# A patch embedding moved ahead of the last third of a convolution, and the VectorE step that reads that third moved five steps later

## The chip, the core and the metric

The kernel runs on one core of one Trainium2 chip. The metric is the device time of one execution in microseconds; it is given as the median of several runs. A profile is one more execution, taken by the hardware profiler.

## The reference, cut to what matters

```python
h = patch_embed(x)                     # 32 images, 16x16 patches, 256 tokens of 192 along a Hilbert curve
h = concat([h, txt], axis=1)           # plus 77 text tokens: 333 tokens an image
h = h + sdconv(layernorm(h))           # attention by a dynamic convolution of width 9, 12 heads
h = h + moe(layernorm(h))              # 8 experts, top 2, hidden 512

def sdconv(q):
    key  = pointwise(depthwise9(q)) + pw_b
    w    = softmax((key * q) @ ak_w + ak_b)        # 9 weights for each token and head
    v    = q @ pt_w.T + pt_b
    return sum(w[k] * shift(v, k) for k in range(9))
```

The mixture routes each token to its two best experts, with a capacity for each expert.

## The kernel before, in words

The kernel has two phases. The second is the mixture: tiles of 256 routed rows go through the experts' weights. The first phase, in which the change lies, works on 16 pairs of images (p = 0 to 15) in 8 iterations of two pairs (it = 0 to 7, p = 2 it). At the same time it carries a group of four images (g = it - 1) through the windowed sum on VectorE, and an older group (h = it - 2) through the second layer norm and the routing. GpSimd scatters the routed rows of a still older group (it - 3) to memory.

Every engine has its own list of instructions, written out by hand and executed in order; semaphores tie the lists together. The order is fixed by the source alone.

For one pair TensorE does these things. `patch(p)` (L1157, 48 fp32 matmuls in two halves, semaphore `h_ready`) embeds the patches into `bankH`. `transposes(p)` (L1169, nine, three for each third) turns the normalised rows; the first two thirds go to two banks, and the last third waits until ScalarE has emptied one. `conv(p, t)` (L1183, 27 matmuls) makes third t of the key (`key_ready`); its last nine wait for VectorE's `low_tiles(p)` (L752). `values(p, c)` (L1196, L1201) makes the values and `scores(p, c)` (L1215) the attention scores, one block c after the other, since ScalarE has to empty `bankN` in between. `logits` is a generator whose steps (L1231, L1245, L1247) are put between the matmuls of `conv(p + 1, 1)` and `conv(p + 1, 2)` for it > 1. `counts_before(h)` (L1256, L1257) closes an iteration.

ScalarE does, in this order at the end of an iteration: `values_out(p + 1, 2)` (L574), `normalise(p + 2)` (L554, nine instructions), `tiles_out(p + 2)` (L565, L566, after each third of the transposes), for it > 1 `gate_exponential(h)` (L627, waits for `gap_ready`), and `scores_out(p + 1)` (L584, L586, three blocks, `kern_evac`).

VectorE does `patches_out(p)` (L733, reads `bankH`), `attend(p, t)` (L743, reads the key of third t and gives `ca_done`, for which `scores` waits), `low_tiles(p)` (L752), `softmax_top(g)` (L772 to L776) and `softmax_end(g)` (L782 to L786) on the window's scores, and `top_two(h)` (L840 to L869), in which L863 gives `gap_ready`. Between these, `part(n)` takes the next n steps of the windowed sum: a step is one multiplication (L792), one addition (L810), or the statistics of a finished slice (L827, L834).

SyncE issues the stores and loads. `store(p + 1)` waits for the third `kern_evac` of the pair, and `load_window(it, 1)` waits until that store has landed. `softmax_top` of the next iteration waits for this load:

```python
sp.wait_ge(kern_evac, 3 * p + 3)          # store(p)
sp.wait_ge(row_stored[u], 64 * (g + 1))   # load_window(g, u)
dve.wait_ge(vk_loaded[g % 2], loads(g, 3))  # softmax_top(g)
```

GpSimd does the small arithmetic of both layer norms (L421 to L427) and, for it > 2, two runs of indirect scatters, `scatter(it - 3, 0)` with seven and `scatter(it - 3, 1)` with fifteen (L139).

Of the kernel before, what the change touches and what calls it, by code (L numbers as in the profile page):

```python
# [36 lines left out]
NPAIR = B // 2  # L37
# [24 lines left out]
def build(nc, x, txt, wpatch, tokb, dw, pw, pwb, akA, akB, akb, ptA, ptB, ptb, wg, wgpair, W1, W2,  # L62
# [19 lines left out]
    with top:  # L82
# [63 lines left out]
        with st:  # L146
# [148 lines left out]
            def last(p):  # L295
                return p == NPAIR - 1
# [419 lines left out]
            def _(dve):  # L716
# [11 lines left out]
                def patches_out(p):  # L728
                    u = p % 2
                    wait(dve, row_stored[u], 64 * (p // 2))  # L730
                    for c in range(2):
                        dve.wait_ge(h_ready, 2 * p + c + 1)
                        V.tensor_tensor(rowb[u][:, c, :, D:2 * D],  # L733
                                        bankH[c][:, 0:2 * D].rearrange("p (m d) -> p m d", m=2),
                                        tokb_sb[:, :].rearrange("p (m d) -> p m d", m=2), ALU.add)\
                            .then_inc(h_in_rows, 1)

                def attend(p, t):

                    u = p % 2  # L740
                    dve.wait_ge(key_ready, 3 * p + t + 1)
                    wait(dve, kern_ready, 3 * p - 3)
                    V.scalar_tensor_tensor(ca[u][:, t, :], bankK[(u + t) % 2][:, 0:L],  # L743
                                           pwb_sb[:, t // 2:t // 2 + 1], ca[u][:, t, :],
                                           ALU.add, ALU.mult).then_inc(ca_done, 1)
# [22 lines left out]
                def softmax_top(g):  # L768
                    own = kb[g % 2]
                    dve.wait_ge(vk_loaded[g % 2], loads(g, 3))  # L770
                    kbf = own[:, :, :].rearrange("p (r h) k -> p r (h k)", h=H)
                    a = done(V.tensor_tensor(kbf, kbf, akb_sb[:, :].unsqueeze(1).to_broadcast([128, R, H * K]), ALU.add))  # L772
                    after(a)
                    a = done(V.tensor_reduce(kmax[:, :], own[:, :, :], AX.X, ALU.max))
                    after(a)
                    V.tensor_tensor(own[:, :, :], own[:, :, :], kmax[:, :].unsqueeze(2).to_broadcast([128, R * H, K]),  # L776
                                    ALU.subtract).then_inc(sc_ready, 1)
# [94 lines left out]
                def offsets(g):  # L872

                    dve.wait_ge(pre_ready, g + 1)
                    done(V.tensor_tensor(off[:, :], bankN[:, CN:CN + 16], base[:, :], ALU.add))
                    a = done(V.tensor_tensor(base[:, :], base[:, :], bankN[:, CN + 16:CN + 32], ALU.add))
                    after(a)
                    dve.sem_inc(pre_read, 1)
# [186 lines left out]
                def part(n):  # L1065

                    while n and next(sums, False):
                        n -= 1
# [3 lines left out]
                for it in range(NG):  # L1072
                    p, g, h = 2 * it, it - 1, it - 2
                    attend(p, 0)
                    if it:
                        patches_out(p + 1)
                    if it > 2:
                        offsets(h - 1)
                        places(h - 1)
                    if it > 1:  # L1080
                        part(2)
                    attend(p, 1)
                    if it:
                        softmax_top(g)
                    attend(p, 2)
                    if it > 1:
                        part(9)
                        low_tiles(p + 1)
                        part(5)
                    if it:  # L1090
                        softmax_end(g)
                        weighted[0] = it
                    if it < 2:
                        low_tiles(p + 1)
                    if it == 1:
                        part(12)
                    attend(p + 1, 0)
                    if not last(p + 1):
                        patches_out(p + 2)
                    part(6)  # L1100
                    attend(p + 1, 1)
                    part(8)
                    attend(p + 1, 2)
                    if it > 1:
                        top_two(h)
                    part(6 if it > 1 else 10)
                    if not last(p + 1):
                        low_tiles(p + 2)
                    part(3 if it > 1 else 5)
# [37 lines left out]
            def _(pe):  # L1147
                T_ = nc.tensor

                def patch(p):  # L1150
                    u = p % 2
                    pe.wait_ge(x_loaded[u], 16 * (p // 2 + 1))
                    for c in range(2):
                        wait(pe, h_in_rows, 2 * p + c - 1)
                        for m in range(2):
                            for kc in range(KC):
                                mm = T_.matmul(bankH[c][:, m * D:(m + 1) * D],  # L1157
                                               xb[u][:, m, kc * TI + c * 128:kc * TI + c * 128 + 128],
                                               wp_sb[:, kc, :], start=(kc == 0), stop=(kc == KC - 1))
                        mm.then_inc(h_ready, 1)  # L1160
# [12 lines left out]
                def conv(p, t, beside=None, at=()):  # L1173

                    u = p % 2
                    pe.wait_ge(qT_done, 3 * p + t + 1)
                    wait(pe, ca_done, 3 * p + t - 1)
                    n = 0
                    for part_, half in ((0, 0), (1, 0), (0, 1)):
                        if half:  # L1180
                            pe.wait_ge(low_done, p + 1)
                        for k in range(K):
                            mm = T_.matmul(bankK[(u + t) % 2][:, 0:L], conv_w[:, t // 2, part_, k, :],  # L1183
                                           qT[u][:, half, t, k:k + L], start=(n == 0), stop=(n == 3 * K - 1))
                            if n == 3 * K - 1:
                                mm.then_inc(key_ready, 1)
                            if n in at:
                                next(beside)
                            n += 1

                def values(p, c):
                    u = p % 2
                    pe.wait_ge(qT_done, 3 * p + 3)
                    wait(pe, v_evac, 3 * p + c)
                    T, lo = CT[c], PAD + 128 * c
                    T_.matmul(bankV[0:T, 0:2 * D], pick[:, 0:T], bias16[:, :], start=True, stop=False)  # L1196
                    for half, parts in ((0, (0, 1)), (1, (0,))):
                        for t, cols, ws in ((0, slice(0, D), slice(0, D)), (1, slice(D, 2 * D), slice(0, D)),
                                            (2, slice(0, 2 * D), slice(D, 3 * D))):
                            for part_ in parts:  # L1200
                                mm = T_.matmul(bankV[0:T, cols], qT[u][:, half, t, lo:lo + T], pt16[:, part_, ws],  # L1201
                                               start=False, stop=(half == 1 and t == 2))
                    mm.then_inc(v_ready, 1)
# [64 lines left out]
                for it in range(NG):  # L1268
                    p, h = 2 * it, it - 2
                    router = logits(h, p + 1) if it > 1 else None  # L1270
                    for t in range(3):
                        conv(p, t)
                        values(p, t)
                    if p + 2 < NPAIR:
                        patch(p + 2)
                    transposes(p + 1)
                    for c in range(3):
                        scores(p, c)
                    conv(p + 1, 0)
                    values(p + 1, 0)  # L1280
                    conv(p + 1, 1, router, (4, 13, 22) if it > 1 else ())
                    values(p + 1, 1)
                    conv(p + 1, 2, router, (8, 14, 20, 26) if it > 1 else ())
                    values(p + 1, 2)
                    if p + 3 < NPAIR:
                        patch(p + 3)
                    if not last(p + 1):
                        transposes(p + 2)
                    for c in range(3):
                        scores(p + 1, c)  # L1290
                    if it > 1:
                        counts_before(h)
# [356 lines left out]
```

## Time and profile before

| | us |
|---|---|
| median of 3 runs | 1398.53 |
| lowest and highest | 1397.36, 1398.77 |
| span of the profiled execution | 1437.1 |

The span reaches from the first to the last instruction of the profiled execution; no other time of that execution is listed, and what lies around the span would only add to it. In the profile, PE is TensorE's matmuls, PEld its weight loads, DVE VectorE, ACT ScalarE, POOL GpSimd, and SP SyncE. The starts of matmuls are recorded and their ends are modelled. "remote" as the end of a wait means that the profile finds no instruction whose recorded end fits it. A row of a timeline merges neighbouring instructions of one kind; the number in brackets is the idle time of the engine before them and what ended it. Where an iteration begins is read from the first matmul of `conv(p, 0)`.

### The profile page before, as it was taken

What the parts mean: (1) busy time and instruction counts of PE and PEld (TensorE: products, weight loads), DVE (VectorE), ACT (ScalarE), POOL (GpSimd) and SP (SyncE); (2) the same over time, 40 slices, a digit from 0 to 9 for tenths busy, and PEclk for the clock granted to TensorE, in tenths of its full rate; (3) what the DMA queues carried; (4) which work ended last, traced back from release to release, by engine and by line L of the source; (5) the groups of instructions that cost most, each with busy time, mean ns of one, the idle gap of its engine ahead of it and who ended that gap; (6) DMA issues with size and microseconds to landing.
All of it is one profiled execution on the core that took longest, in us unless ns stands there. A gap on an engine that the chain in (4) does not pass through costs nothing. (4 is left out here: it accounts for less than half of the span.)

```text
span 1437.1 us, 32220 instructions
## 1 busy us (share of the span) xinstructions
PE 1152.1 (80%) x9280; PEld 959.0 (67%) x9281; DVE 990.7 (69%) x2207; ACT 571.0 (40%) x1685; POOL 672.5 (47%) x534
## 2 busy tenths in 40 slices
PE   5898796886779698675363089999999999999995
PEld 4676575665557576554233068888888888888995
DVE  5117938996979969699997367666666666666663
ACT  2433354544425354252124045444444444444442
POOL 1000220663655546375677626455545455454554
PEclk9899797997979889785685589999999999999998
DMA  9069994655626555454912174544444444444442
GB/s 312 7 171 323 329 320 136 177 162 130 187 91 187 132 153 133 108 141 123 308 45 65 54 138 57 64 63 51 61 64 53 61 63 56 59 59 58 65 63 29
DMA packets 210933, 174.42 MB, mean 121 GB/s; under 512 B 118233, under 2 KB 194439, under 8 KB 210849
## 3 DMA queue, kind: packets, MB, share of 16 engines
q1 hardware_dynamic: 166592, 114.66, 32.6%
q0 software_dynamic: 34000, 33.80, 14.4%
q10 hardware_dynamic: 10256, 24.88, 4.7%
q8 instruction: 47, 0.77, 0.2%
q14 instruction: 38, 0.30, 0.1%
HBM read 69.39 MB, written 87.89 MB: 109 GB/s over the span
## 5 line engine op out<-in xcount | busy, mean ns | idle before, releaser
L1421 POOL DMA_INDIRECT out<-yb,meta x175 | 287.6, 1644 | 302.0 <-DMA out<-yb,meta 173.7
L139 POOL DMA_INDIRECT expert_inputs<-slot_rows,slots x176 | 223.1, 1268 | 68.5 <-issue 59.1
L1448 ACT ACTIVATE silu<-bankG 128x256 f32<-128x256 f32 (+1 forms) x368 | 137.1, 373 | 295.6 <-PE bankG L1530 292.6
L1490 DVE TENSOR_TENSOR hidden<-silu,bankU 128x256 f32<-128x256 f32 (+1 forms) x368 | 150.0, 408 | 132.6 <-PE bankU L1530 84.0
L1183 PE MATMUL bankK<-normedT,conv_w 128*128 128x333 f16 x1296 | 229.9, 337 | 10.9 <-DVE normedT L752 5.6
L1183 PEld LDWEIGHTS bankK<-normedT,conv_w 128*128 128x128 f16 x1296 | 139.1, 110 | 82.5 <-DVE normedT L752 6.6
L810 DVE TENSOR_TENSOR hidden_group<-hidden_group,prod 128x960 f32<-128x960 f32 (+1 forms) x135 | 175.4, 1299 | 0.5
L792 DVE TENSOR_TENSOR prod<-window_values,kb 128x960 f32<-128x960 f32 (+1 forms) x135 | 173.4, 1291 | 3.4
L1543 PE MATMUL bankY<-expert_weights,hidden_high 128*128 x700 | 172.4, 246 | 0.9
L1544 PE MATMUL bankY<-expert_weights,hidden_high 128*128 x700 | 172.7, 247 | 0.0
L1545 PE MATMUL bankY<-expert_weights,hidden_low 128*128 x700 | 172.2, 246 | 0.0
L1444 ACT CAST hidden_high<-hidden 128x256 f16<-128x256 f32 (+1 forms) x368 | 142.9, 388 | 52.0 <-DVE hidden L1490 50.0
L1484 DVE TENSOR_TENSOR hidden_low<-hidden,hidden_high 128x256 f16<-128x256 f32 (+1 forms) x368 | 150.3, 408 | 13.4 <-ACT hidden_high L1444 1.5
L1526 PE MATMUL bankG<-xeT,expert_weights 128*128 128x256 f16 (+1 forms) x368 | 99.1, 269 | 59.4 <-DMA xeT<-expert_inputs 50.2
L421 POOL TENSOR_TENSOR tmp<-variance,pool_constants 128x6 f32<-128x6 f32 x16 | 8.4, 524 | 279.7 <-ACT normed L535 279.7
L1157 PE MATMUL bankH<-wp_sb,patches 128*128 128x192 f32 x768 | 129.6, 330 | 10.4 <-DMA tokb_sb<-in_tokb 10.4
L1157 PEld LDWEIGHTS bankH<-wp_sb,patches 128*128 128x128 f32 x768 | 127.4, 193 | 10.1 <-DMA tokb_sb<-in_tokb 10.1
L1465 DVE TENSOR_SCALAR yb<-bankY,slot_weight 128x192 f32<-128x192 f32 x175 | 65.3, 413 | 65.8 <-PE bankY L1545 65.8
L1526 PE MATMUL bankU<-xeT,expert_weights 128*128 128x256 f16 (+1 forms) x368 | 99.1, 269 | 0.1
L1529 PE MATMUL bankG<-xeT,expert_weights 128*128 128x256 f16 (+1 forms) x368 | 98.8, 269 | 0.0
L1528 PE MATMUL bankG<-xeT,expert_weights 128*128 128x256 f16 (+1 forms) x368 | 98.8, 268 | 0.0
L1530 PE MATMUL bankG<-xeT,expert_weights 128*128 128x256 f16 (+1 forms) x368 | 98.7, 268 | 0.0
(202 smaller groups left out, 2445.2 us busy)
## 6 DMA issues: line engine op xcount, KB each, us to landing
patches<-in_x SPq DMA_DIRECT2D x16, 1536.0 KB, 9.0
expert_inputs<-slot_rows ACTq DMA_DIRECT2D x6, 3430.0 KB, 20.1
token_rows<-rowbuf SPq DMA_DIRECT2D x32, 492.0 KB
window_values<-token_rows SPq DMA_DIRECT2D x32, 264.0 KB
hidden_group<-token_rows SPq DMA_DIRECT2D x32, 264.0 KB
window_values<-token_rows SPq DMA_DIRECT2D x32, 192.0 KB
kb<-token_rows SPq DMA_DIRECT2D x32, 148.5 KB
token_rows<-rowbuf SPq DMA_DIRECT2D x32, 148.0 KB
```

The costliest lines, as they stand in the source:

```text
L139: nc.gpsimd.indirect_dma_start(out=xslots[:, :], out_offset=bass.IndirectOffsetOnAxis(ap=idx[g % 2][:, k, r:r + 1], axis=0), in_=xrow[g % ...
L792: return V.tensor_tensor(to[:, 0:(hi - lo) * D].rearrange("p (a d) -> p a d", d=IPG), vx[g % 2][:, (lo + k) * D:(hi + k) * D].rearrange("p ...
L810: added[k] = done(V.tensor_tensor(acc, acc, prod[k % 2][:, 0:(hi - lo) * D], ALU.add))
L1157: mm = T_.matmul(bankH[c][:, m * D:(m + 1) * D], xb[u][:, m, kc * TI + c * 128:kc * TI + c * 128 + 128], wp_sb[:, kc, :], start=(kc == 0), ...
L1183: mm = T_.matmul(bankK[(u + t) % 2][:, 0:L], conv_w[:, t // 2, part_, k, :], qT[u][:, half, t, k:k + L], start=(n == 0), stop=(n == 3 * K ...
L1421: nc.gpsimd.indirect_dma_start(out=out[:, :], out_offset=bass.IndirectOffsetOnAxis(ap=to, axis=0), in_=yb[v][:, c, :] if real else yb[v][0 ...
L1484: V.tensor_tensor(hl[v][:, j, 0:s], hf[j % 2][:, 0:s], hh[v][:, j, 0:s], ALU.subtract)\
L1490: V.tensor_tensor(hf[j % 2][:, 0:s], sg[j % 2][:, 0:s], bankU[j][:, 0:s], ALU.mult)\
L1526: T_.matmul(o, w(0, lo), high, start=True, stop=False)
L1543: T_.matmul(o, hh[v][:, j, cs], w(0, j), start=(j == 0), stop=False)
L1544: T_.matmul(o, hh[v][:, j, cs], w(1, j), start=False, stop=False)
L1545: mm = T_.matmul(o, hl[v][:, j, cs], w(0, j), start=False, stop=(j == NJ - 1))
```

## The change

TensorE takes `patch(p + 3)` ahead of `conv(p + 1, 2)` instead of after `values(p + 1, 2)`. This holds in every iteration that has a pair p + 3, so in iterations 0 to 6. In iterations 2 to 6 VectorE does 13 steps of the windowed sum instead of 8 ahead of `attend(p + 1, 2)`, and one instead of six after `top_two(h)`; the number of steps of an iteration stays as it was. No instruction is added or removed, and no other engine's list is touched.

```diff
@@ VectorE
                     attend(p + 1, 1)
-                    part(8)
+                    late = 5 if it > 1 and p + 3 < NPAIR else 0
+                    part(8 + late)
                     attend(p + 1, 2)
                     if it > 1:
                         top_two(h)
-                    part(6 if it > 1 else 10)
+                    part(6 - late if it > 1 else 10)
                     if not last(p + 1):
                         low_tiles(p + 2)
@@ TensorE
                     values(p + 1, 1)
+                    if p + 3 < NPAIR:
+                        patch(p + 3)
                     conv(p + 1, 2, router, (8, 14, 20, 26) if it > 1 else ())
                     values(p + 1, 2)
-                    if p + 3 < NPAIR:
-                        patch(p + 3)
                     if not last(p + 1):
                         transposes(p + 2)
```

## Rows read from the trace of the kernel before

**Rows 1.** The page: its first line, the span.
```profile
span 1437.1 us, 32220 instructions
```

**Rows 2.** Iteration 6: length, busy us of PE, PEld, DVE, ACT, POOL, clock, DMA share, GB/s.
```profile
511.25:596.99 85.74, 66.63 (x431) 53.71 (x432) 72.47 (x114) 36.83 (x117) 47.22 (x43) 0.86 0.48 131
```

**Rows 3.** TensorE's timeline, iteration 6 (start, us, engine, line, operation, count, idle before).
```profile
561.38 1.44 PE L1183 MATMUL bankK<-normedT,conv_w 128*128 128x333 f16 x9
...
564.30 0.55 PE L1231 MATMUL bankT<-identity,group_normed 128*128 128x128 f32 x3 [1.49 <-ACT group_normed L596]
...
571.40 7.96 PE L1157 MATMUL bankH<-wp_sb,patches 128*128 128x192 f32 x48
...
579.20 0.74 PE L1169 MATMUL bankT<-identity,normed 128*128 128x128 f32 x6
...
589.74 0.82 PE L1169 MATMUL bankT<-identity,normed 128*128 128x128 f32 x3 [9.79 <-ACT conv_attn L566]
```

**Rows 4.** ScalarE's timeline, same stretch of iteration 6.
```profile
571.60 0.49 ACT L574 ACTIVATE rowbuf<-bankV 77x384 f32<-77x384 f32 x1 [2.70 <-PE bankV L1201]
...
571.99 3.56 ACT L554 ACTIVATE normed<-rowbuf,rstd 128x192 f32<-128x192 f32 x9
...
588.91 0.44 ACT L565 CAST normedT<-bankT 128x333 f16<-128x333 f32 x1 [13.36 <-remote]
```

**Rows 5.** The waits: engine and line, waited for, total us, times, longest.
```profile
ACT normedT L565 <- remote: 52.2, 4, 13.4
```

**Rows 6.** GpSimd's timeline, iteration 6: first and last of fifteen scatters.
```profile
566.50 1.97 POOL L139 DMA_INDIRECT expert_inputs<-slot_rows,slots  x1 [0.17 <-issue]
...
585.98 0.98 POOL L139 DMA_INDIRECT expert_inputs<-slot_rows,slots  x1 [0.30 <-issue]
```

**Rows 7.** TensorE's timeline, end of iteration 2, where GpSimd scatters nothing.
```profile
239.36 7.96 PE L1157 MATMUL bankH<-wp_sb,patches 128*128 128x192 f32 x48
...
247.16 0.74 PE L1169 MATMUL bankT<-identity,normed 128*128 128x128 f32 x6
...
254.76 3.40 PE L1183 MATMUL bankK<-normedT,conv_w 128*128 128x333 f16 x14
```

**Rows 8.** ScalarE's timeline, same stretch of iteration 2.
```profile
247.64 0.44 ACT L565 CAST normedT<-bankT 128x333 f16<-128x333 f32 x1 [4.14 <-PE bankT L1169]
...
249.68 0.22 ACT L627 ACTIVATE ex<-gap 128x11 f32<-128x11 f32 x1
...
253.55 0.22 ACT L586 ACTIVATE rowbuf<-bankN 77x72 f32<-77x72 f32 x1
```

**Rows 9.** VectorE's timeline, end of iteration 5 and iteration 6.
```profile
505.66 1.20 DVE L752 TENSOR_TENSOR normedT<-conv_attn,normedT 128x999 f16<-128x999 f32 x1 [3.02 <-ACT conv_attn L566]
...
517.98 0.56 DVE L743 SCALAR_TENSOR_TENSOR conv_attn<-bankK,pwb_sb,conv_attn 128x333 f32<-128x333 f32 x1 [7.79 <-PE bankK L1183]
...
526.56 1.40 DVE L772 TENSOR_TENSOR kb<-kb,akb_sb 128x1188 f32<-128x1188 f32 x1 [0.22 <-DMA window_values<-token_rows]
...
574.18 0.56 DVE L743 SCALAR_TENSOR_TENSOR conv_attn<-bankK,pwb_sb,conv_attn 128x333 f32<-128x333 f32 x1
...
578.21 0.16 DVE L863 TENSOR_TENSOR gap<-m 128x11 f32<-128x11 f32 x1
...
579.44 1.33 DVE L810 TENSOR_TENSOR hidden_group<-hidden_group,prod 128x1152 f32<-128x1152 f32 x1
...
587.21 1.13 DVE L792 TENSOR_TENSOR prod<-window_values,kb 128x960 f32<-128x960 f32 x1
```

**Rows 10.** VectorE's timeline, end of iteration 2 and start of iteration 3.
```profile
240.18 0.56 DVE L743 SCALAR_TENSOR_TENSOR conv_attn<-bankK,pwb_sb,conv_attn 128x333 f32<-128x333 f32 x1
...
270.13 1.40 DVE L772 TENSOR_TENSOR kb<-kb,akb_sb 128x1188 f32<-128x1188 f32 x1 [1.32 <-DMA window_values<-token_rows]
```

**Rows 11.** VectorE's timeline, end of iteration 0.
```profile
96.72 1.20 DVE L752 TENSOR_TENSOR normedT<-conv_attn,normedT 128x999 f16<-128x999 f32 x1 [10.85 <-ACT conv_attn L566]
```

**Rows 12.** VectorE's timeline, iteration 1.
```profile
143.30 1.02 DVE L733 TENSOR_TENSOR rowbuf<-bankH,tokb_sb 128x384 f32<-128x384 f32 x2 [1.23 <-DMA token_rows<-rowbuf]
```

## The prediction

> **What bounds the kernel now.** I read five views in this order: the page, for the span [rows 1]; the busy time of one iteration [rows 2]; the timelines of the four engines over that iteration's end [rows 3, 4, 6, 9]; the waits [rows 5]; and the same places in iterations 2, 0 and 1, where something is missing or different [rows 7, 8, 10 to 12].
>
> Iteration 6 lasts 85.74 us, and VectorE, the busiest engine, works 72.47 us of them [rows 2]. The reader should ask what stretches 72 to 86. The place is the end of the iteration. TensorE's records of `patch(p + 3)` start at 571.40 and those of the first two thirds of `transposes(p + 2)` end at 579.94 [rows 3]. ScalarE's only open condition for its copy is that semaphore, yet it starts at 588.91, after 13.36 us of idling that the profile puts down to "remote" [rows 4]. TensorE then waits 9.79 us for that copy [rows 3]. At the same place of iteration 5 VectorE waits 3.02 us for it and 7.79 for the next convolution [rows 9]. GpSimd's fifteen scatters run from 566.50 to 586.96 [rows 6]: the copy starts 2 us after the last of them. Four waits of this kind make 52.2 us [rows 5]. In iteration 2, which has no such scatters, the same copy follows its transposes at once, at 247.64 after 247.16 [rows 7, 8]. So in this profile something holds back TensorE's report of finished work while the scatters run. From the start of the patch to the next `conv(p, 0)` it takes 15.40 us in iteration 2 (239.36 to 254.76) [rows 7] and 25.59 us in iteration 6 (571.40 [rows 3] to the iteration's end at 596.99 [rows 2]): a hold costs 10.2 us, four cost 41 us.
>
> The span is 1437.1 us [rows 1], the median of the runs 1398.53. The runs without a profiler are 38.6 us shorter, although what lies around a span can only add. The four holds are the one block of this size that I find, and 41 is near 38.6. I therefore take it that the timed runs have no holds, or only short ones, and make the sum against the median, with iteration 2's end as the model of an end without a hold. The Trainium skill, Runtime: NRT & Kernel Launch, under The ~15µs preamble/postamble breakdown, puts a profile's total about 6.2 us above the reported time; by that figure 32.4 us would be left for the holds, 8.1 each, so 2.1 us of each would survive in the timed runs, and by it the sum below would be about 8 us smaller, 1416.
>
> What then bounds an iteration from 3 on? Two chains of nearly one length, both from one `softmax_top` to the next, which I call S (526.56 in iteration 6) [rows 9].
>
> The first is VectorE's own work: it is at `low_tiles(p + 2)` at 588.34 (the multiplication of 587.21 and its 1.13 us) [rows 9]. The work from there to the next S is read one iteration earlier: `low_tiles` at 505.66, S at 526.56, and in between 7.79 and 0.22 us of waiting, so 12.9 us of work [rows 9]. Without a wait VectorE would be at the next S at 601.2.
>
> The second goes through memory: scores, their copy by ScalarE, store, window load, S. In iteration 2 the third copy ends at 253.77 [rows 8] and S starts at 270.13, released by the load [rows 10]: a leg of 16.36 us. Without a hold, the third copy of iteration 6 ends as long after the patch's start as in iteration 2, 253.77 - 239.36 = 14.41 us, so at 585.81; the next S is at 602.17, a period of 75.6 us. The two chains differ by a microsecond, the one through memory ends last, and nothing of VectorE's 72.47 us is changed by a reordering. So whatever delays the copy of the scores now moves S one for one.
>
> **The change, part by part.**
>
> *The patch goes first.* It needs its input and `patches_out(p + 2)`, both long there in iterations 2 to 6. It starts at 561.38 instead of the convolution and covers the 1.49 us that `logits` waited for ScalarE [rows 3]. The 48 matmuls take 7.80 us (571.40 to 579.20) [rows 3], so `conv(p + 1, 2)` starts at 569.18, and with its values ends 10.02 - 1.49 = 8.53 us later, at 577.7 instead of 571.4.
>
> *What loses its cover.* Before, ScalarE took the last values and normalised pair p + 2 behind the patch: 571.60 to 575.55, 3.95 us [rows 4], done before TensorE asked at 579.2. Now nothing lies between. The values are done at 577.7, copy and normalising end at 577.9 + 3.95 = 581.9, and the transposes start there, 2.7 us later than 579.2. TensorE idles 4.1 us. Priced alone this would be 2.7 us an iteration.
>
> *The later attend.* Five steps (579.44 to 587.21) go ahead of it: 7.77 us [rows 9]. It starts at 581.95 instead of 574.18; the key, ready by 577, does not hold it. VectorE loses nothing by itself. But `top_two`, and with it `gap_ready`, moves by the same 7.77: from 578.37 (578.21 and 0.16) [rows 9] to 586.14. ScalarE has `gate_exponential` ahead of `scores_out(p + 1)`, so all three score copies queue behind that wait. Before, `gap_ready` was there 3 us early. Now the exponential starts at 586.14, and the third copy ends 4.09 us later (249.68 to 253.77) [rows 8], at 590.23. The scores on TensorE wait for these copies, `counts_before` and the next `conv(p + 2, 0)` behind them.
>
> So the third copy ends at 590.23 instead of 585.81: 4.4 us, which contains the 2.7 above. With the leg of 16.36 us, S falls at 606.6, a period of 80.0 us. VectorE waits there. Iterations 3 to 6: 4 x 4.4 = 17.6 us. Bounds: if the leg is 3 us shorter without the profiler, VectorE's own chain sets the old S at 601.2 and the new one is at 603.6, 2.4 us each, 9.6; if the scores run at the lower clock after TensorE's new idle time, about 0.7 us more each, 20.4.
>
> *Iteration 2.* Here the exponential was ready to run at 249.68 [rows 8]. Its new `gap_ready` is 240.18 [rows 10] + 7.77 + 4.19 (574.18 to 578.37) [rows 9] = 252.14: 2.5 us, and S of iteration 3 was already waiting for the load [rows 10].
>
> *Iteration 0.* VectorE has no windowed sums yet and idles 10.85 us for ScalarE's copy of the transposes [rows 11], so TensorE and ScalarE set the pace. Patch and convolution together take as long as before, then the uncovered 3.95 us and a hand-over of 0.2 follow: 4.1 us.
>
> *Iteration 1.* VectorE's patch copy waits for a store [rows 12], and the moved patch waits for this copy; the end is paced by stores too. Between 0 (memory hides it) and iteration 0's 4.1 I take half, 2.0, since rows of both kinds are there.
>
> The sum: 17.6 + 2.5 + 4.1 + 2.0 = 26.2 us, so 1398.5 + 26.2 = 1424.7 us. Its own range goes from 9.6 + 2.5 + 4.1 + 0 = 16 (1415) to 20.4 + 2.5 + 4.1 + 4.1 = 31 (1430).
>
> **The rivals.**
>
> *The holds are in the timed runs too, and the moved patch escapes them.* The patch would end at 569.2, when two or three of fifteen scatters are out [rows 6], and its semaphore would not be caught. Then a period of 85.7 [rows 2] turns into 80.0: 4 x 5.7 = 22.8 us gained against 8.6 lost in iterations 0 to 2, 14 us net: 1384. It decides from a hold of more than 4.4 + 8.6/4 = 6.6 us in the timed runs. For it: the hold is plain in the profile, and it may be real. Against: 38.6 us would then have to be found elsewhere.
>
> *The holds are real and follow the patch.* Scatters still run until 586.96, and what TensorE reports behind the patch, the key and the values, could be held until about 588.9: the attend would come 7.0 us after 581.95. Then nothing is gained and some 7 us an iteration are lost on top of the early 8.6: about 1435. Iteration 6's own last values, reported at 571.60 five microseconds into the scatters [rows 4], speak against it.
>
> *No change.* VectorE's work is the same, and if the window load had slack, nothing would show. The leg would have to be under 601.2 - 590.2 = 11 us instead of 16.36, and iterations 0 to 2 hidden by stores: 1398 to 1401. The Trainium skill, Perfetto Trace Analysis, Identifying Performance Opportunities, says that a kernel improves mainly through its most contended engine; by that rule a change that leaves VectorE's work alone does nothing, the result of this rival. The 1.32 us wait of [rows 10] speaks against it here.
>
> **How the numbers follow.** My forecast has 0.72; holds that are real and escaped 0.17; no change 0.06; holds that follow 0.05. About 0.2% (2.8 us) is what a measurement of this kernel can tell from none. Slower 0.77, same 0.06, faster 0.17. The range leaves out the faster case and the far end: from 1395, no change, to 1432.
>
> **What would show it.** In the profile after: ScalarE's L554 of pair p + 2 right after L574, and transposes some 4 us after the last values; L627 directly behind L863, no longer behind the tiles; the wait of L772 for the window load at 3 to 5 us in iterations 4 to 7; periods from S to S near 80 us. If the profile's hold goes with the moved patch, the row "remote" is gone and the span comes within some 5 us of the timed median, at about 1425. The prediction is wrong if the holds are part of the timed runs, if L627 does not wait, or if L772 finds its load there.

## The result and the profile after

Before: 1397.94 us (median of 4 runs). After: 1435.56 us (median of 4, 1430.54 to 1438.54). The ratio is 1.0263, with a 95% interval of 1.0235 to 1.029: 37.6 us slower. The forecast was slower, 1424.7, with a range up to 1432. The direction is right; the size lies outside the range.

The span of the profiled execution is 1436.5 us, against 1437.1 [rows 1]. The two profiles side by side would say that nothing changed. The runs say otherwise, because the profiled execution of before was not like the timed ones (first experiment).

TensorE's timeline after, end of iteration 6 (start, us, engine, line; lines behind L1102 are one higher than before):

```profile
561.64 7.96 PE L1158 MATMUL bankH<-wp_sb,patches 128*128 128x192 f32 x48
569.45 1.44 PE L1184 MATMUL bankK<-normedT,conv_w 128*128 128x333 f16 x9
...
581.97 1.38 PE L1170 MATMUL bankT<-identity,normed 128*128 128x128 f32 x6 [4.04 <-ACT normed L554]
583.65 0.82 PE L1170 MATMUL bankT<-identity,normed 128*128 128x128 f32 x3 [0.31 <-ACT conv_attn L566]
584.26 1.05 PE L1216 MATMUL bankN<-akA_sb,conv_attn 128*128 128x72 f32 x4
```

ScalarE's and then VectorE's, the same stretch:

```profile
578.36 3.56 ACT L554 ACTIVATE normed<-rowbuf,rstd 128x192 f32<-128x192 f32 x9
582.82 0.44 ACT L565 CAST normedT<-bankT 128x333 f16<-128x333 f32 x1 [0.91 <-PE bankT L1170]
...
586.35 0.21 ACT L627 ACTIVATE ex<-gap 128x11 f32<-128x11 f32 x1 [1.06 <-DVE gap L863]
...
590.37 0.22 ACT L586 ACTIVATE rowbuf<-bankN 77x72 f32<-77x72 f32 x1
```

```profile
582.21 0.53 DVE L743 SCALAR_TENSOR_TENSOR conv_attn<-bankK,pwb_sb,conv_attn 128x333 f32<-128x333 f32 x1
582.66 0.24 DVE L840 COPY lg<-bankN 128x88 f32<-128x88 f32 x1
586.14 0.16 DVE L863 TENSOR_TENSOR gap<-m 128x11 f32<-128x11 f32 x1
...
597.58 0.57 DVE L743 SCALAR_TENSOR_TENSOR conv_attn<-bankK,pwb_sb,conv_attn 128x333 f32<-128x333 f32 x1 [4.16 <-PE bankK L1184]
...
606.90 1.40 DVE L772 TENSOR_TENSOR kb<-kb,akb_sb 128x1188 f32<-128x1188 f32 x1 [0.97 <-DMA window_values<-token_rows]
```

These times can be laid beside those of the prediction, because iteration 6 happens to begin at nearly the same moment in both profiles (S at 526.85 here, 526.56 there): the holds had cost the profile before about what the change cost this one. The reader sees three things. The patch stands first and the convolution starts behind it without the 1.49 us of [rows 3]. TensorE idles 4.04 us for `normalise(p + 2)`, which nothing covers any more (seven of the nine waits below; the other two, one at the start and one in iteration 7, stand in the kernel before as well). And the first transposes take 1.38 us where they took 0.74 [rows 3]. This is the number that the forecast did not have. It could have been read from the kernel before: in iteration 7 of its profile, at 620.34, six transposes behind a wait of 5.73 us for L554 take 1.37 us. Windows show what goes with it; the columns are length, busy time of five engines, granted clock, DMA share, GB/s. After, over the transposes and scores of iterations 0 and 6:

```profile
98.30:106.30 8.00, 6.45 (x30) 5.53 (x31) 1.20 (x1) 3.46 (x12) 0.00 (x0) 0.50 0.01 2
581.90:590.80 8.90, 6.09 (x28) 5.26 (x28) 8.36 (x27) 3.79 (x15) 3.96 (x5) 0.50 0.16 54
```

Before (the profile of the first experiment), the same two places:

```profile
92.80:98.50 5.70, 3.92 (x32) 3.21 (x31) 1.20 (x1) 3.28 (x12) 0.00 (x0) 0.95 0.00 0
544.70:551.20 6.50, 4.13 (x29) 3.42 (x27) 6.29 (x9) 3.43 (x14) 4.98 (x6) 0.79 0.18 63
```

Behind its 4 us of idling TensorE runs this stretch at a granted clock of 0.50, the lower of its two levels (1.2 GHz); without the idling at 0.95 and 0.79. The stretch takes 8.0 instead of 5.7 us, and 8.9 instead of 6.5, of which 1.26 is a wait of the scores for their copy behind the exponential.

The waits of after that answer to [rows 5] (engine, line, what it waited for, total us, times, longest):

```profile
PE bankT L1170 <- ACT normed L554: 42.4, 9, 7.7
ACT ex L627 <- DVE gap L863: 20.6, 5, 10.5
DVE kb L772 <- DMA window_values<-token_rows: 16.2, 6, 7.9
PE bankH L1158 <- DVE rowbuf L733: 3.7, 1, 3.7
```

The row "remote" of [rows 5] is gone. The first row reads as below in the kernel before (profile of the first experiment). Its two waits, 7.7 and 5.7 us, come back as 7.7 and 6.5; the seven of 4.03 or 4.04 us, 28.2 us together, are the change's:

```profile
PE bankT L1169 <- ACT normed L554: 13.4, 2, 7.7
```

The second and third rows did not grow: in that profile of the kernel before the exponential waits 20.3 us and the window load is waited for 16.3 us. In iterations 3 to 6 the exponential waits for `gap_ready` only in 5 and 6 (0.62 and 1.06 us), and the S that follows each of these iterations waits 0.62, 1.60, 0 and 0.97 us for its load. VectorE waits earlier, in `attend`, for the key of the next pair: 6.02, 4.95, 4.64 and 4.16 us there, the last of them in the timeline above. The last row is new. In iteration 1 the moved patch waits for VectorE's patch copy, and its 48 matmuls, 7.96 us long in iteration 6, take 10.95, at a granted clock of 0.73 over this stretch.

### The profile page after: what moved, and what is told of

Read it like the earlier page. It is cut to its first block and busy times, and to the rows that moved or that the text cites. A ratio compares the mean times of both kernels' runs of the same rounds, so it can differ in the third digit from the quotient of the medians.

```text
span 1436.5 us, 32220 instructions
## 1 busy us (share of the span) xinstructions
PE 1170.0 (81%) x9280; PEld 974.7 (68%) x9281; DVE 987.5 (69%) x2207; ACT 571.1 (40%) x1685; POOL 675.5 (47%) x534
## 5 line engine op out<-in xcount | busy, mean ns | idle before, releaser
L139 POOL DMA_INDIRECT expert_inputs<-slot_rows,slots x176 | 219.8, 1249 | 73.9 <-issue 59.3
L1445 ACT CAST hidden_high<-hidden 128x256 f16<-128x256 f32 (+1 forms) x368 | 142.9, 388 | 52.5 <-DVE hidden L1491 51.5
L1485 DVE TENSOR_TENSOR hidden_low<-hidden,hidden_high 128x256 f16<-128x256 f32 (+1 forms) x368 | 150.1, 408 | 13.5 <-ACT hidden_high L1445 1.3
L1158 PE MATMUL bankH<-wp_sb,patches 128*128 128x192 f32 x768 | 136.6, 341 | 14.0 <-DMA tokb_sb<-in_tokb 10.3
L1527 PE MATMUL bankG<-xeT,expert_weights 128*128 128x256 f16 (+1 forms) x368 | 99.3, 270 | 58.8 <-DMA xeT<-expert_inputs 49.8
L1158 PEld LDWEIGHTS bankH<-wp_sb,patches 128*128 128x128 f32 x768 | 134.7, 202 | 14.0 <-DMA tokb_sb<-in_tokb 10.0
L1527 PE MATMUL bankU<-xeT,expert_weights 128*128 128x256 f16 (+1 forms) x368 | 99.2, 270 | 0.1
L1531 PE MATMUL bankG<-xeT,expert_weights 128*128 128x256 f16 (+1 forms) x368 | 98.8, 269 | 0.0
L1531 PE MATMUL bankU<-xeT,expert_weights 128*128 128x256 f16 (+1 forms) x368 | 98.8, 269 | 0.0
L1530 PE MATMUL bankG<-xeT,expert_weights 128*128 128x256 f16 (+1 forms) x368 | 98.8, 269 | 0.0
```

The costliest lines, as they stand in the source:

```text
L139: nc.gpsimd.indirect_dma_start(out=xslots[:, :], out_offset=bass.IndirectOffsetOnAxis(ap=idx[g % 2][:, k, r:r + 1], axis=0), in_=xrow[g % ...
L1158: mm = T_.matmul(bankH[c][:, m * D:(m + 1) * D], xb[u][:, m, kc * TI + c * 128:kc * TI + c * 128 + 128], wp_sb[:, kc, :], start=(kc == 0), ...
L1527: T_.matmul(o, w(0, lo), high, start=True, stop=False)
L1530: T_.matmul(o, w(0, F1 + lo), both, start=False, stop=False)
L1531: T_.matmul(o, w(1, F1 + lo), both, start=False, stop=True).then_inc(ready, 1)
```

## The experiments

The short diffs stand against the kernel after, unless said otherwise. Most comparisons below are by the starts of L772, the first step of `softmax_top`, in each profile. "it 0" is its first start; "it 1" and "it 2" are the next two distances, which contain the ends of these iterations; "it 3-6" is the mean of the next four, the tail the last. In us, with the median and its difference from the kernel before, measured beside it:

```
kernel                     it 0   it 1  it 2  it 3-6  tail   median  to before
before, again (E1)         113.7  75.5  77.9  75.2    87.7   1396.7   -0.9
after                      121.8  80.9  83.2  80.2    88.1   1435.6  +37.6
E2 patch alone             122.1  78.2  84.3  79.5    88.1   1429.9  +32.3
E3 late attend alone       114.7  75.6  81.9  79.8    88.1   1417.8  +20.2
E4 gate behind scores      121.4  80.6  85.1  80.2    89.4   1435.4  +37.2
E5 patch in it 0, 1 only   121.8  80.7  78.3  75.2    87.7   1407.4   +9.8
E6 normalise first         114.0  79.3  83.2  79.9    88.1   1423.7  +25.5
E7 both moves              115.3  77.6  79.3  77.9    89.4   1411.7  +13.5
E8 idle time filled        119.3  78.2  80.8  79.2    88.2   1425.4  +27.3
E9 patch, normalise first  115.4  77.7  80.9  78.3    87.7   1415.1  +17.5
E10 before, both moves     115.5  75.4  79.3  75.2    88.9   1398.9   +1.4
E11 logits read early      115.2  77.4  83.3  78.6    89.5   1417.6  +20.0
E13 late three             115.6  77.7  79.7  75.8    88.1   1403.4   +5.8
```

A start or a distance of one profile can stand 2 to 3 us off by itself: kernels with the same work there have 113.7 to 115.5 in it 0 (E1, E3, E10), and 78.2 to 80.9 in it 1 (E2, E5, after).

**E1, the kernel before once more.** No edit.

> The kernel before, unchanged, profiled once more. Theory: the holds at the end of iterations 3 to 6 belong to the one profiled execution shown of before; the timed runs have none. Then the time is 1398 and, if this profile is taken in an undisturbed execution, its span is 2 us below the time (1396), softmax_top follows softmax_top after 75 us in iterations 3 to 7, and the copy of the transposes starts within 1 us of them. Rival: the holds are in every execution and 1437 is what the profiler sees of it; then the waits of 13 us are there again and the span is again some 39 us above the time.

Measured: 1396.65 us, ratio 0.9994 (0.9985 to 1.0004), and its own profiled execution has a span of 1393.4 us at a time of 1395.38. ScalarE's copy behind the transposes of iteration 6, and GpSimd's first and last scatter there:

```profile
545.28 0.44 ACT L565 CAST normedT<-bankT 128x333 f16<-128x333 f32 x1 [4.14 <-PE bankT L1169]
```

```profile
531.49 1.97 POOL L139 DMA_INDIRECT expert_inputs<-slot_rows,slots  x1 [0.17 <-issue]
550.96 0.97 POOL L139 DMA_INDIRECT expert_inputs<-slot_rows,slots  x1 [0.30 <-issue]
```

The copy follows its transposes (544.79) while the scatters run. There is no hold. The periods of iterations 3 to 6 are 75.2, where the prediction had worked out 75.6 for an iteration without one. So the holds of [rows 4, 5] belonged to one profiled execution and the time lies without them, as the prediction took it. The Trainium skill, Runtime: NRT & Kernel Launch, under The ~15µs preamble/postamble breakdown, puts the profile's total 6.2 us above the reported time. The prediction applied that to the span; here the time lies 2.0 us above the span (1395.38 and 1393.4; after 1438.54 and 1436.5), so the measurement decides, and the 32.4 us that the prediction worked out from the 6.2 fall.

**E2, the patch alone.** VectorE as before.

```diff
-                    late = 5 if it > 1 and p + 3 < NPAIR else 0
+                    late = 0
```

> TensorE's half of the change alone: the patch goes first, VectorE's attend stays behind eight steps. Theory of the prediction: the normalising on ScalarE is uncovered (2.7 us an iteration in 2 to 6), the attend waits some 3 us for its key, gap_ready is there before ScalarE asks for it, and iterations 0 and 1 cost the 12 us that the profile of the change shows: about 1398 + 13.5 + 12 = 1424. Rival: the place of the attend costs nothing, all comes from the patch: the time of the whole change, 1435.

Measured: 1429.91, ratio 1.0241 (1.0218 to 1.0265). The patch alone costs 32.3 of the 37.6 us. That is 6 us more than the sum of the expectation, which had 2.7 us for each of iterations 2 to 6; in this profile each of 3 to 6 is 4.3 us longer than before (79.5 and 75.2). VectorE does wait for the key, 1.7 to 3.1 us in these iterations.

**E3, the late attend alone.** The patch at its old place.

```diff
-                    if p + 3 < NPAIR:
-                        patch(p + 3)
                     conv(p + 1, 2, router, (8, 14, 20, 26) if it > 1 else ())
                     values(p + 1, 2)
+                    if p + 3 < NPAIR:
+                        patch(p + 3)
```

> VectorE's half alone: the attend five steps later in iterations 2 to 6, the patch at its old place behind the values. Theory: gap_ready comes 7.8 us later, the exponential of the gate holds ScalarE's copies of the scores by 4.4 us in iterations 3 to 6 and by 2.5 in iteration 2: 1398 + 20 = 1418. Rival: the price of the change is TensorE's lost cover alone; then this is 1398.

Measured: 1417.75, ratio 1.0151 (1.0123 to 1.0179), as the theory had it. The exponential waits for `gap_ready` 2.47 us in iteration 2 and 3.64, 4.25, 3.65 and 3.66 us in 3 to 6, which is the queue of the prediction. In iteration 6:

```profile
570.50 0.21 ACT L627 ACTIVATE ex<-gap 128x11 f32<-128x11 f32 x1 [3.66 <-DVE gap L863]
```

32.3 and 20.2 add up to 52.5, and both together cost 37.6: the two delays lie side by side in iterations 2 to 6, and each hides most of the other. With the patch moved too, this wait is gone from iterations 2 to 4 and 0.62 and 1.06 us in 5 and 6.

**E5, the patch in iterations 0 and 1 only**, with late = 0 as in E2.

```diff
+                    if it < 2:
+                        patch(p + 3)
                     conv(p + 1, 2, router, (8, 14, 20, 26) if it > 1 else ())
                     values(p + 1, 2)
+                    if it > 1 and p + 3 < NPAIR:
+                        patch(p + 3)
```

> The patch goes first in iterations 0 and 1 alone, all else as before. From the profile of the change (softmax_top of iteration 2 comes 12.2 us later than before): 1398 + 12 = 1410. By the terms of the prediction, 4.1 and 2.0: 1404. If the stores of iterations 1 and 2 hide it: 1398.

Measured: 1407.4, ratio 1.0067 (1.0046 to 1.0088): 9.8 us where the prediction had 4.1 + 2.0 = 6.1. The expected 1410 rested on the profile after, and it is near.

**E8, TensorE's idle time filled.** The whole change, and 24 further matmuls into a bank that the transposes overwrite.

```diff
                     if not last(p + 1):
+                        for k in range(24):
+                            T_.matmul(bankT[p % 2][:, 0:L], conv_w[:, 1, 0, k % K, :],
+                                      qT[(p + 1) % 2][:, 0, 2, k % K:k % K + L], start=True, stop=True)
                         transposes(p + 2)
```

> The whole change, and 24 further matmuls on TensorE (3.6 us, into a bank that the transposes overwrite) ahead of transposes(p + 2), where it otherwise idles 4 us for the normalised tiles. They move nothing else. Theory (the part of the loss that the sum did not have is the lower clock after this idle time: in iteration 0 transposes and scores take 2.4 us longer at a granted clock of 0.50, in the others about 1 us): seven times, 7 to 9 us back, 1427. Rival (the clock does not matter, the missing part lies in stores and loads): 1435 or more.

Measured: 1425.43, ratio 1.0189 (1.0174 to 1.0205), 10.1 us below the whole change. TensorE's timeline in iteration 0, then windows around the same two places; the first begins with the further matmuls, the second reaches into the next convolution:

```profile
93.81 3.58 PE L1290 MATMUL bankT<-normedT,conv_w 128*128 128x333 f16 x24
98.01 0.80 PE L1170 MATMUL bankT<-identity,normed 128*128 128x128 f32 x6 [0.62 <-ACT normed L554]
```

```profile
95.50:104.50 9.00, 6.60 (x48) 4.76 (x46) 1.20 (x1) 5.74 (x19) 0.00 (x0) 0.94 0.00 0
573.40:582.50 9.10, 6.18 (x37) 4.93 (x38) 8.69 (x19) 4.36 (x14) 4.42 (x5) 0.74 0.29 100
```

The transposes start about as late as after (98.01 and 98.35 in iteration 0), but the clock stays at 0.94 and 0.74 instead of 0.50 (over the transposes and scores alone at 0.98 and 0.85), and a kernel with more work is 10 us faster. By the starts it gains 2.5 us in iteration 0, about as much in 1 and 2, and 1.0 in each of 3 to 6, where the exponential now waits 0.35 to 1.07 us. This is the missing part.

**E6, the cover given back.** The whole change, and ScalarE normalises ahead of the last values' copy.

```diff
-                    values_out(p + 1, 2)
                     if not last(p + 1):
                         normalise(p + 2)
+                    values_out(p + 1, 2)
```

> The whole change, and ScalarE normalises pair p + 2 ahead of the copy of pair p + 1's last values, so that it lies beside the convolution again. Theory (TensorE's 4 us of waiting for the normalised tiles, and the lower clock behind it, are the whole cost of the early patch; the queue behind the late gap_ready is a second cost, of its own, which hides behind the first): iteration 0 and 1 come back in full, and iterations 2 to 6 are left with the late exponential, so the time is that of the late attend alone, 1418; TensorE's wait on L554 is gone and the granted clock over the scores of iteration 0 is 0.9 instead of 0.50. Rival (the early patch costs through something else, its stores or loads): 1428 or more.

Measured: 1423.68, ratio 1.0184 (1.0167 to 1.0202). Iteration 0 comes back in full, and the clock over its transposes and scores is 1.00. Iteration 1 does not, and the expected 1418 is missed by 6 us: in all five kernels with the early patch and this edit (E6, E7, E9, E11, E13) the second S starts at 192.6 to 193.3, in three with the patch at its old place (E1, E3, E10) at 189.3 to 190.9. The moved patch waits there for VectorE's patch copy, 5.8 us in this run and 7.3 in E13, and its matmuls then take 11.05 and 10.04 us instead of 7.96; no run removes this wait, so its price is not shown. Iterations 3 to 6 gain nothing (79.9), because the late exponential now sets them. ScalarE in iteration 6:

```profile
575.79 0.21 ACT L627 ACTIVATE ex<-gap 128x11 f32<-128x11 f32 x1 [3.96 <-DVE gap L863]
```

**E4, the exponential behind the scores.** The whole change with the other queue opened.

```diff
-                    if it > 1:
-                        gate_exponential(it - 2)
                     scores_out(p + 1)
+                    if it > 1:
+                        gate_exponential(it - 2)
```

> The whole change, and ScalarE's gate_exponential moved behind scores_out(p + 1). Theory (what the late attend costs beside the early patch is the queue on ScalarE: the exponential waits for gap_ready ahead of the score copies): the third score copy then comes as long after S as with the early patch alone, about 62.7 us instead of 63.7, the period of iterations 3 to 6 falls from 80.2 to about 79, and the time to that of the early patch alone, about 1430. Rival (the attend's place on VectorE costs by itself): no gain, 1435. Rival (the queue is the whole cost): 1405 or less.

Measured: 1435.37, ratio 1.0267 (1.025 to 1.0283): nothing. With the tiles 4 us late and the scores at the lower clock, the score copies are as late without this queue. The expected 5 us did not come.

**E7, both moves on ScalarE.** The edits of E6 and E4 together.

> The whole change with both: normalising ahead of the last values' copy, and gate_exponential behind the score copies. Theory (two queues on ScalarE are the whole of the cost, each hides the other's removal): both gone, the kernel is back at the time of before, 1397, from 1392 (scores 1.5 us earlier, and VectorE's own chain then sets a period of 74.6) to 1401. Rival (something in TensorE's or VectorE's order costs by itself): 1405 or more.

Measured: 1411.69, ratio 1.0099 (1.0083 to 1.0114). The exponential's queue, worth nothing alone, is worth 12 us once the tiles are in time (1423.68 to 1411.69). But 13.5 us stay, and the theory of two queues falls. TensorE in iteration 6:

```profile
562.06 1.10 PE L1216 MATMUL bankN<-akA_sb,conv_attn 128*128 128x72 f32 x4 [2.55 <-DVEq L842]
```

The scores wait for VectorE: for `attend(p + 1, 2)` (L743), whose output they multiply, and for the copy of the logits behind it (L840), whose bank they share.

**E11, the logits read early.** E7, with the first copy of `top_two` three steps ahead of the late attend.

```diff
-                    part(8 + late)
+                    part(8 + max(late - 3, 0))
+                    if it > 1:
+                        read_logits(h)
+                    part(min(late, 3))
                     attend(p + 1, 2)
                     if it > 1:
-                        top_two(h)
+                        top_two(h, False)
```

> The whole change with both ScalarE moves, and VectorE copies the router's logits out three tap steps ahead of the late attend instead of behind it. Theory (what is left of the loss, 13.5 us, is the scores' wait on TensorE for this copy, 2.55 us in iteration 6, and the lower clock behind that wait): the wait on the copy is gone from the scores of iterations 3 to 6, the period falls from 78.0 to between 75 and 76, and the time is 1399 to 1402. Rival (the late attend costs through something else, the key or the queue of VectorE): 1408 or more.

Measured: 1417.6, ratio 1.0146 (1.0117 to 1.0175), 5.9 us slower than E7. The wait has only changed its name:

```profile
568.26 1.13 PE L1226 MATMUL bankN<-akA_sb,conv_attn 128*128 128x72 f32 x4 [2.25 <-DVE conv_attn L743]
```

It is the attend itself that the scores need. The early copy adds waits of its own, for the router's last matmuls: 2.77 us in iteration 2, 0.46 in iteration 6.

**E9, early patch, normalising first, the attend at its old place** (the edits of E2 and E6).

> The early patch with ScalarE's normalising ahead of the last values' copy, and the attend at its old place (late = 0). Theory (the attend's old place waits for the convolution that now ends behind the patch: in the whole change with both ScalarE moves that convolution ends 49.8 us after S, the attend's old place is at 47.1): VectorE waits some 2.5 us an iteration for the key, its own chain of 74.6 becomes 77, four iterations give 7 to 10 us: 1405. Rival (this wait has room): 1397 or less.

Measured: 1415.09, ratio 1.0121 (1.0092 to 1.0149). VectorE waits for the convolution that now ends behind the patch, and the period becomes 78.3. The wait is the expected one, the price is 17.5 us and not 7 to 10:

```profile
558.54 0.56 DVE L743 SCALAR_TENSOR_TENSOR conv_attn<-bankK,pwb_sb,conv_attn 128x333 f32<-128x333 f32 x1 [2.75 <-PE bankK L1184]
```

**E13, the attend three steps later instead of five**, with the edit of E6.

> The whole change with normalising ahead of the last values' copy, gate_exponential at its old place, and the attend three tap steps later instead of five. Theory (the attend then falls at 51 us after S, when the key is there since 49.8, the logits are read before the transposes end, and the exponential is due as the scores are): none of the three waits is left, VectorE's own chain of 74.6 sets the period, and the time is 1393 to 1399. Rival (three steps are enough for the two waits on top_two): 1405 or more.

Measured: 1403.39, ratio 1.0045 (1.0025 to 1.0066), the best of the kernels with an early patch in every iteration, and still slower than before; neither the theory's 1399 nor the rival's 1405 is reached. In iteration 6 neither the key nor the attend is waited for, but the exponential still waits a little:

```profile
555.43 0.21 ACT L627 ACTIVATE ex<-gap 128x11 f32<-128x11 f32 x1 [1.10 <-DVE gap L863]
```

**E10, the kernel before with both moves on ScalarE.**

> The kernel before with both moves on ScalarE alone (normalising ahead of the last values' copy, gate_exponential behind the score copies). Theory (before the change neither wait is on the path, and the later exponential costs 1.3 us in the last iteration, as in the two runs with it): 1398 to 1400, no difference of 0.2%. Rival (the moves gain by themselves): 1394 or less, and the remaining loss of the whole change with both moves would be larger than 13.5 us.

Measured: 1398.92, ratio 1.0015 (1.0 to 1.0031). The moves do nothing by themselves; what they give back in E6 and E7 is what the change had taken.

## Why the prediction was right and where it was wrong

**No holds in the timed runs: right.** E1 shows it. The two rivals built on holds fall with it; that the second of them had worked out about 1435 is chance, since no hold is in the time.

**The patch goes first and covers the wait of `logits`: right.** The convolution follows at 569.45 with no wait (predicted 569.18).

**The lost cover: right in place and idle time, wrong in price.** TensorE idles 4.04 us (predicted 4.1). The step that failed is what comes behind this idling. The prediction named the lower clock only as a bound, "about 0.7 us more each" in iterations 3 to 6, and left it out of the sum, and out of iterations 0 to 2 altogether. The rows show 0.50 over transposes and scores in iterations 0 and 6, and E8 prices it at 10.1 us for the seven iterations (11.7 by the starts of the two profiles).

**The terms, with the clock apart.** By E8's starts, iteration 0 costs 119.3 - 115.5 = 3.8 to 119.3 - 113.7 = 5.6 us (predicted 4.1), iteration 1 78.2 - 75.5 = 2.7 (2.0), iteration 2 80.8 - 77.9 = 2.9 (2.5), iterations 3 to 6 4 x (79.2 - 75.2) = 16.0 (17.6). The predicted sum of 26.2 us and E8's measured 27.3 agree, in part by luck: the 2.5 of iteration 2 stood for the exponential's queue, and in E8 and after the exponential waits for nothing there, so the lost cover made that term. 26.2 and the 10.1 make 36.3 of the 37.6. So the sum was short by one term, the clock. The upper end of 1432 had 2.8 us for it (four times 0.7) and was short by the rest.

**The path of iterations 3 to 6: right in its numbers, incomplete in its cause.** `gap_ready` came at 586.30, where L863 ends (predicted 586.14), the third copy ended at 590.59 (590.23), the memory leg took 16.31 us (16.36), S came at 606.90 (606.6), and the mean period was 80.2 (80.0). But the prediction made the exponential's queue the reason and the uncovered normalising a part of it ("contains the 2.7"). E2 and E3 show two delays of nearly one length, each alone (79.5 and 79.8), and E4 and E6 show them side by side: opening the one queue gives nothing, restoring the cover gives nothing in these four iterations, and opening both gives 2.3 us of the 5.0. Two of the prediction's own signs failed with it. In iterations 2 to 6 L627 waits for L863 only in 5 and 6, and for 1.06 us at most; and VectorE does not wait 3 to 5 us at S but at most 1.6, since it has already waited 4.2 to 6.0 us for the next pair's key: a late TensorE delays VectorE by a second way, which the prediction left out. It also missed a third wait, that the scores need the late attend's own output; it lay behind the other two and is seen in E7 and E11.

**The late attend: "VectorE loses nothing by itself", right for VectorE alone.** E9 shows what it is for: without it VectorE waits 2.75 us for the key. With three steps instead of five (E13) the key is in time in iteration 6 and the exponential still 1.1 us late, so there is little time between the two; other numbers of steps have no run.

**The rival of no change, by VectorE's work: wrong.** VectorE works 72.78 us of iteration 6 after (80.1 us long), 72.47 before [rows 2], and the kernel is 37.6 us slower. The Trainium skill, Perfetto Trace Analysis, Identifying Performance Opportunities, looks for gain at the most contended engine; here a change that leaves that engine's work alone moved the time by 2.6%, through the order of the others.

**Open:** what the late attend adds on top of the early patch (32.3 to 37.6) is measured by E2, but its cause has no run; E4 shows that the exponential's place is not it. The remaining 5.8 us of E13 lie in iterations 1 to 6 (0.6 us in each of 3 to 6); in iteration 1 the moved patch's wait for the patch copy stands out (E6), but what it costs was not measured. That this wait belongs to the moved patch the prediction had right.

## What to carry to other kernels

An independent block of work that stands between a producer and its consumer is cover for whatever lies in between, on all engines; before moving it, list every hand-over that it hides, and price each as if the others were gone, because parallel delays hide each other and give nothing back one at a time. Where a move opens a gap of some 4 us on TensorE, as here, price the stretch behind the gap at the lower clock and not only the gap itself; a stretch behind a like gap in the trace before may already show the price. When the span of a profile and the timed runs disagree by more than what lies around a span, profile the same kernel again before comparing two profiles.

## What the runs showed of the hardware

One profiled execution of one unchanged kernel had four waits of ScalarE for TensorE's report of finished transposes, together 52.2 us [rows 5], and a span of 1437.1; another had none and 1393.4, with the same scatters running beside the same transposes. What held the reports was not tried.

In iteration 0, TensorE without work for 4 us came back at a granted clock of 0.50 for the next 8 us of short matmuls; with 3.6 us of matmuls of no use in this gap the same matmuls ran at 0.98, and the kernel was 10.1 us faster for seven such places.
